# The low halves of the expert weights subtracted on VectorE instead of GpSimd

## The chip, the core and the metric

The kernel runs on one core of a Trainium2 chip. Its time is the device time of one execution in microseconds (us). Three executions took 453.1, 453.2 and 453.44 us; the median is 453.2 us. Beside them stands one execution with the hardware profiler on, from which every row below comes.

The engines are TensorE (PE in the profile; PEld are its weight loads), VectorE (DVE), ScalarE (ACT), GpSimd (POOL) and SyncE (SP), which here only issues DMAs. Each works through its own instructions in order. An instruction may wait for semaphores, and everything behind it on that engine waits with it.

## The reference

The inputs are `x` of 4 batches of 512 tokens with 512 numbers each, two matrices per batch (`fside`, 512x512, and `ctx`, 512x256), and the weights of 8 experts. The reference does two things, each added to `x`:

```
x = x + quant_expert(layernorm(x), fside[b], ctx[b])     # int8-rounded products, one "expert" per batch
x = x + mixture(layernorm(x), router, gate, up, down)    # 8 experts, the best 2 per token

quant_linear(x, w):  s = sqrt(max|x| by column / max|w| by column)
                     xs, ws = x / s, w * s
                     scales = max| . | by row / 127
                     out = round(xs / scale) @ round(ws / scale).T * both scales
quant_expert(x, w1, w2): gate, up = split(quant_linear(x, w1));  quant_linear(silu(gate) * up, w2)
mixture: softmax of x @ router, top 2 per token; for those experts down(silu(gate(x)) * up(x)), weighted
```

The products of the mixture are computed from 16-bit halves: each expert weight is split into a high half (float16) and a low half (bfloat16), where low = weight - high.

## The kernel before

The kernel has two parts with a barrier between them.

The **first part** takes the four batches through the quantised expert, writes the sum back to `out`, normalises it, stores the normalised tokens to DRAM and computes the router's scores. Besides, and without any tie to the batches, it loads the weights of the 8 experts, two experts per batch, and splits them: three matrices per expert (gate, up, down), so six pieces 0 to 5 in each batch and 24 in all. A piece is 128 partitions by 1024 numbers. SyncE loads piece m into one of three staging buffers (`load expert m`), ScalarE writes its high half (`high m`, L567), and GpSimd subtracts to get the low half (`low m`, L340). The next load into the same buffer waits for that subtraction.

The **second part** sorts the tokens by expert and runs 39 tiles of 128 tokens through gather, two matmul stages with the split weights, and a scatter that adds into `out`. It begins when every engine is through the first part.

The order of the first part is written out by hand: one list of step names per engine (`POOL_ORDER`, `DVE_ORDER`, ...). The function `woven` runs over the list in six passes; a step named in `TWO_AHEAD` works on a batch two further on than the pass, one in `ONE_AHEAD` one further on, the others on the pass's own batch. So one pass mixes the end of one batch, the middle of the next and the beginning of the one after. The pieces of the experts are two ahead: they are in passes 1 to 4 alone. In the profile pass 1 is about 0 to 36 us, pass 2 to 79, pass 3 to 128, pass 4 to 176, and passes 5 and 6 to 228.

The steps of one pass, in the order of the work that the prediction follows:

- `gate` (VectorE, L484) scales the gate half of the first product; ScalarE scales the up half and takes the silu (L578, L580); `gate times up` (GpSimd, L377) multiplies them.
- `w2 columns`, `w1 columns`, `a columns`, `x columns` (VectorE, L412) take column maxima of what TensorE has transposed; `ratio 2` and `ratio 1` (L435) divide them; `root 2` and `root 1` (GpSimd, L357) take square roots.
- `smoothing 2` and `smoothing 1` (VectorE, L442, L445) give the factors that TensorE spreads into rows (`rows 2`, `rows 1`, L628). `smooth a` and `smooth x` (VectorE, L472, L466) multiply activations by a row that lies in PSUM; `smooth w2` and `smooth w1` (GpSimd, L370, L366) multiply the weights by a row that ScalarE has copied to SBUF (L530).
- `a scales`, `w2 scales`, `x scales`, `w1 scales` (VectorE) each take a row maximum (L453), a small `scalar_tensor_tensor` of two to four columns with both tensors in SBUF (L455) and a reciprocal (L458).
- ScalarE scales up and rounds (L552), TensorE transposes, ScalarE takes the transposed tiles (L561), TensorE multiplies (L655).
- `product 2` (VectorE, L495) takes the second product out of PSUM, `residual` (GpSimd, L384) adds it to `x` in four pieces, `moments 2` (VectorE, L399) and `deviation 2` (GpSimd, L346 to L351) give mean and spread, `normalise 2` (ScalarE, L520) writes the normalised tokens. ScalarE then goes on to the up half of the next batch, and the circle is closed.

Of the kernel before, what the change touches and what calls it, by code (L numbers as in the profile page):

```python
# [10 lines left out]
ALU = mybir.AluOpType  # L11
# [17 lines left out]

SP_ORDER = ["load x", "load expert 0", "load expert 1", "load w1", "store x1", "load expert 2", "load expert 3",  # L30
            "load expert 4", "store tokens", "load expert 5", "load x again", "load w2"]
POOL_ORDER = ["deviation 2", "deviation 1", "low 0", "gate times up", "low 1", "root 2", "low 2", "root 1", "smooth w2",
              "low 3", "smooth w1", "low 4", "residual", "low 5"]
DVE_ORDER = ["moments 2", "moments 1", "gate", "w2 columns", "w1 columns", "a columns", "ratio 2", "x columns", "ratio 1",
             "smoothing 2", "smooth a", "smoothing 1", "a scales", "smooth x", "w2 scales", "x scales", "w1 scales",
             "product 2"]
ACT_ORDER = ["high 0", "high 1", "normalise 2", "up and silu", "tokens B", "normalise 1", "high 2", "tokens A",
             "rows 2", "high 3", "rows 1", "a up", "high 4", "scores B", "high 5", "scores A", "w2 up", "a transposed",
             "w2 scale row", "w2 transposed", "x up", "w1 up", "x transposed", "w1 transposed", "w1 scale row"]
# [72 lines left out]
def upto(b, per_batch, j=None):  # L112

    return b * per_batch + (per_batch if j is None else j + 1)
# [6 lines left out]
def block_kernel(nc, x, w1, w2, router_w, gate_w, up_w, down_w, out):  # L121
# [4 lines left out]
    J = T // P  # L126
# [9 lines left out]
    PPB = 3 * EPB  # L136
# [4 lines left out]
    with ExitStack() as ctx:  # L141
# [6 lines left out]
        sem = Signals(nc, ctx)  # L148
# [57 lines left out]
        x1 = tmp("x1", [P, J, D], F32)  # L206
# [8 lines left out]
        ratio = [tmp(f"ratio{k}", [P, n], F32) for k, n in ((0, C), (1, IC))]  # L215
# [13 lines left out]
        def staged(m):  # L229

            return stage[:, m % 3].rearrange("p (c f) -> p c f", c=C if m % 3 < 2 else FC)

        def parts(b, m):

            e = b * EPB + m // 3
            if m % 3 < 2:
                cols = slice(m % 3 * F, (m % 3 + 1) * F)
                return gu_hi[:, e, :, cols], gu_lo[:, e, :, cols]
            return dn_hi[:, e], dn_lo[:, e]
# [79 lines left out]
        def _(pool):  # L319
# [13 lines left out]
            pool.memset(onesb[:], 1.0).then_inc(sem("constants"), 1)  # L333
            pool.memset(zeros[:], 0.0).then_inc(sem("zeroed"), 1)

            def low(m, b):

                hi, lo = parts(b, m)
                pool.wait_ge(sem("hi_done"), upto(b, PPB, m))
                pool.tensor_tensor(lo, staged(m), hi, ALU.subtract).then_inc(sem("lo_done"), 1)  # L340

            def deviation(which, b):


# [34 lines left out]
            def residual(b):  # L379

                pool.wait_ge(sem("x_again"), 16 * upto(b, 1))
                for j in range(J):
# [3 lines left out]
            woven(pool, POOL_ORDER,  # L386
                  {"deviation 1": partial(deviation, 0), "root 1": partial(smoothing_root, 0), "smooth w1": smooth_w1,
                   "root 2": partial(smoothing_root, 1), "gate times up": gate_times_up, "smooth w2": smooth_w2, "residual": residual,
                   "deviation 2": partial(deviation, 1),
                   **{f"low {m}": partial(low, m) for m in range(PPB)}})  # L390

        @block.vector
        def _(dve):
# [82 lines left out]
            def gate(b):  # L476
# [5 lines left out]
                for j in range(J):  # L482
                    bank = ring_h.empty(dve, "product 1", j, b)
                    dve.scalar_tensor_tensor(out=h[:, j, 0:I], in0=bank[:, 0:I], scalar=scale[:, 0, 0, j:j + 1], in1=row_w1[:, 0:I],  # L484
                                             op0=ALU.mult, op1=ALU.mult).then_inc(sem("gate_scaled"), 1)

            def product2(b):
                ring_x.emptied(dve, "w2 scale row", 0, b)
                if not is_first(b):
                    dve.wait_ge(sem("tokens_stored"), 16 * (upto(b, 1) - 1))  # L490
                    ring_q.emptied(dve, "tokens A", 1, b - 1)
                    ring_q.emptied(dve, "tokens B", 1, b - 1)
                for j in range(J):
                    bank = ring_h.empty(dve, "product 2", j, b)
                    dve.scalar_tensor_tensor(out=xn2[:, j], in0=bank, scalar=scale[:, 1, 0, j:j + 1], in1=row_w2[:],  # L495
                                             op0=ALU.mult, op1=ALU.mult).then_inc(ring_h.taken, 1)
# [13 lines left out]
                   "smoothing 2": partial(smoothing, 1), "smooth a": smooth_a,  # L510
                   "a scales": partial(row_scales, 1, 0, av[:], sem("as_ready"), 1),
                   "w2 scales": partial(row_scales, 1, 1, w2_in[:], sem("ds_ready"), 1),
                   "product 2": product2, "moments 2": lambda b: moments(b, 1, x1, sem("x1_ready"), J)})

        @block.scalar
        def _(act):
# [578 lines left out]
```

## Time and profile before

| | |
|---|---|
| median of three executions | 453.2 us (453.1 to 453.44) |
| profiled execution, its own time | 453.71 us |
| its span, first to last instruction | 451.7 us |
| last instruction of the first part (scores, ScalarE) | starts at 227.57 us |
| first instruction of the second part (GpSimd) | 228.60 us |
| busy over the span: PE, DVE, ACT, POOL | 336.2, 218.6, 215.9, 246.5 us |

Busy time is the time in which an engine had an instruction in it, which includes time in which that instruction was held up. What stands in square brackets behind a row of the timeline is the idle time of the engine before it and who ended it.

### The profile page before, as it was taken

To read this page: it belongs to the slowest core of one execution; us is meant where nothing else is said; L and a number is where in the kernel's file an instruction comes from. 1 tells how busy PE (TensorE), PEld (TensorE's weight loads), DVE (VectorE), ACT (ScalarE), POOL (GpSimd) and SP (SyncE) were. 2 spreads that over 40 slices of the span, in tenths; PEclk is the share of its full clock that TensorE was granted. 3 is DMA by queue.
4 is the path that set the end of the run, shared out by engine and by line. 5 is a ranking of instruction groups with operands and counts; after the bars stand their busy time and mean duration, and the time that the engine had idled before them with its cause. 6 is when DMAs were issued, how large, how long until landed. Compare 5 with 4: busy or idle time off the path is not lost. (4 is left out here: it accounts for less than half of the span.)

```text
span 451.7 us, 5849 instructions
## 1 busy us (share of the span) xinstructions
PE 336.2 (74%) x1738; PEld 210.7 (47%) x1738; DVE 218.6 (48%) x450; ACT 215.9 (48%) x394; POOL 246.5 (55%) x247
## 2 busy tenths in 40 slices
PE   0517756686886687785524599999999999999970
PEld 0416443456653574482423355555555555545530
DVE  2574789666983797355049223333333333333320
ACT  3447748844885587642420134443444444444430
POOL 2691596947685596324150425556565656565541
PEclk9855965987586966876555599999999999999995
DMA  8641634556077523500500316575756575655642
GB/s 272 229 158 45 221 147 155 176 202 260 4 238 270 180 102 112 213 0 8 202 24 0 100 23 130 99 134 101 120 115 117 117 119 116 117 119 93 118 51 42
DMA packets 26667, 57.00 MB, mean 126 GB/s; under 512 B 2576, under 2 KB 12816, under 8 KB 24592
## 3 DMA queue, kind: packets, MB, share of 16 engines
q0 software_dynamic: 8816, 20.71, 25.2%
q1 hardware_dynamic: 17824, 35.93, 22.4%
q8 instruction: 16, 0.26, 0.3%
q14 instruction: 11, 0.09, 0.1%
HBM read 37.50 MB, written 19.14 MB: 125 GB/s over the span
## 5 line engine op out<-in xcount | busy, mean ns | idle before, releaser
L1026 PE MATMUL bank_r<-gu_hi,xT 128*128 x312 | 106.5, 383 | 0.0
L801 POOL DMA_INDIRECT out<-y,scatter_at x39 | 61.7, 1583 | 52.3 <-ACT y L972 51.1
L1026 PE MATMUL bank_r<-gu_lo,xT 128*128 x156 | 59.8, 383 | 0.0
L910 DVE SCALAR_TENSOR_TENSOR xT<-bank_t,xT 128x512 f16<-128x512 f32 x39 | 27.0, 692 | 67.4 <-ACT xT L952 62.9
L791 POOL DMA_INDIRECT xg<-tokens,gather_at x39 | 38.5, 986 | 29.3 <-DVE gather_at L900 17.3
L1048 PE MATMUL bank_h<-dn_hi,aT 128*128 x156 | 52.8, 379 | 1.4 <-DVE aT L919 1.4
L972 ACT ACTIVATE y<-bank_h,slot_weight 128x512 f32<-128x512 f32 x39 | 26.8, 687 | 36.8 <-PE bank_h L1048 36.8
L1026 PEld LDWEIGHTS bank_r<-gu_hi,xT 128*128 128x128 f16 x312 | 30.8, 99 | 29.1 <-issue 1.9
L412 DVE TENSOR_REDUCE amax<-bank_t 128x1 f32<-128x512 f32 x48 | 31.2, 684 | 12.3 <-PE bank_t L620 6.1
L340 POOL TENSOR_TENSOR gu_lo<-stage,gu_hi 128x1024 bf16<-128x1024 f32 x16 | 34.0, 2127 | 4.7 <-ACT gu_hi L567 4.7
L952 ACT ACTIVATE xT<-bank_t 128x512 f16<-128x512 f32 x39 | 23.0, 589 | 25.7 <-PE bank_t L1014 25.5
L925 DVE SCALAR_TENSOR_TENSOR gated<-bank_r,gated 128x256 f32<-128x256 f32 x39 | 16.6, 425 | 36.6 <-ACT gated L960 36.6
L960 ACT ACTIVATE gated<-bank_r 128x256 f32<-128x256 f32 x39 | 14.9, 383 | 38.5 <-PE bank_r L1026 37.5
L384 POOL TENSOR_TENSOR x<-x,xn 128x512 f32<-128x512 f32 x16 | 19.8, 1266 | 23.9 <-DVE xn L495 23.9
L1048 PE MATMUL bank_h<-dn_lo,aT 128*128 x78 | 29.6, 379 | 0.0
L690 PE MATMUL bank_t<-identf,w_in 128*128 128x128 f32 x96 | 17.0, 330 | 16.8 <-DMA w_in<-in_fside_BxS2xS 12.8
L1014 PE MATMUL bank_t<-identf,xg 128*128 128x128 f32 x156 | 24.6, 282 | 6.4 <-DMA xg<-tokens,gather_at 6.4
L967 ACT ACTIVATE aT<-bank_q 128x256 f16<-128x256 f32 x39 | 14.9, 383 | 30.0 <-PE bank_q L1037 19.9
L655 PE MATMUL bank_h<-wqT,xqT 128*128 128x512 bf16 x64 | 19.3, 455 | 11.7 <-ACT h L578 10.4
L919 DVE TENSOR_TENSOR aT<-bank_q,aT 128x256 f16<-128x256 f32 x39 | 16.6, 424 | 21.5 <-ACT aT L967 21.5
L1014 PEld LDWEIGHTS bank_t<-identf,xg 128*128 128x128 f32 x156 | 19.7, 145 | 15.0 <-DMA xg<-tokens,gather_at 8.4
L1048 PEld LDWEIGHTS bank_h<-dn_hi,aT 128*128 128x128 f16 x156 | 15.2, 97 | 23.4 <-issue 9.7
(156 smaller groups left out, 663.7 us busy)
## 6 DMA issues: line engine op xcount, KB each, us to landing
x_in<-in_x SPq DMA_DIRECT2D x4, 1024.0 KB, 5.9
stage<-in_L_ffn_gate_proj SPq DMA_DIRECT2D x8, 512.0 KB, 5.9
stage<-in_L_ffn_up_proj SPq DMA_DIRECT2D x8, 512.0 KB, 4.2
w_in<-in_fside_BxS2xS SPq DMA_DIRECT2D x4, 1024.0 KB, 6.4
stage<-in_L_ffn_down_proj SPq DMA_DIRECT2D x8, 512.0 KB, 6.2
x<-in_x SPq DMA_DIRECT2D x4, 1024.0 KB, 5.6
out<-x SPq DMA_DIRECT2D x4, 1024.0 KB, 6.9
tokens<-xn SPq DMA_DIRECT2D x4, 1024.0 KB, 5.4
```

Source lines behind the costliest of these rows:

```text
L340: pool.tensor_tensor(lo, staged(m), hi, ALU.subtract).then_inc(sem("lo_done"), 1)
L384: pool.tensor_tensor(x1[:, j], x1[:, j], xn2[:, j], ALU.add).then_inc(sem("x1_ready"), 1)
L412: dve.tensor_reduce(dst[:, c:c + 1], bank, AX.X, ALU.max, apply_absolute_value=True).then_inc(ring_t.taken, 1)
L655: ins = pe.matmul(bank, lhs[:, c, j * P:(j + 1) * P], rhs[:, c], start=(c == 0), stop=(c == lhs.shape[1] - 1))
L791: pool.indirect_dma_start(out=xg[:, i % XG], out_offset=None, in_=tokens_dram, in_offset=bass.IndirectOffsetOnAxis(ap=gather_at[:, i:i + 1 ...
L801: pool.indirect_dma_start(out=out, out_offset=bass.IndirectOffsetOnAxis(ap=scatter_at[:, i:i + 1], axis=0), in_=y[:, i], in_offset=None, c ...
L910: dve.scalar_tensor_tensor(out=xT[i % 2][:, 1].rearrange("p c t -> p (c t)"), in0=bank_x[:, i % 2], scalar=X_SCALE, in1=xT[i % 2][:, 0].re ...
L952: act.activation(xT[i % 2][:, 0].rearrange("p c t -> p (c t)"), bank_x[:, i % 2], ACT.Copy, scale=X_SCALE).then_inc(sem("x_high"), 1)
L972: act.activation(y[:, i], bank_y[:, i % 2], ACT.Identity, scale=slot_weight[:, i:i + 1]).then_inc(sem("y_taken"), 1)
L1014: ins = pe.transpose(bank_x[:, i % 2, c * P:(c + 1) * P], xg[:, i % XG, c * P:(c + 1) * P], identf[:])
L1026: ins = pe.matmul(bank_gu[:, i % 2], xT[i % 2][:, part, c], rhs[:, cols], start=(c == 0 and n == 0), stop=(c == C - 1 and n == 2))
L1048: ins = pe.matmul(bank_y[:, i % 2], aT[i % 2][:, part, c], rhs[:, cols], start=(c == 0 and n == 0), stop=(c == FC - 1 and n == 2))
```

## The change

The six `low` steps leave `POOL_ORDER` and go into `DVE_ORDER`, and their function moves from the GpSimd block to the VectorE block. The instruction is the same: a `tensor_tensor` subtraction with the staged float32 weights and the float16 high half as inputs, both in SBUF, and a bfloat16 output. Its wait (`hi_done`) and its signal (`lo_done`) are the same. Behind the change line numbers differ by up to 12.

```diff
--- before.py
+++ after.py
@@ -29,11 +29,10 @@
 
 SP_ORDER = ["load x", "load expert 0", "load expert 1", "load w1", "store x1", "load expert 2", "load expert 3",
             "load expert 4", "store tokens", "load expert 5", "load x again", "load w2"]
-POOL_ORDER = ["deviation 2", "deviation 1", "low 0", "gate times up", "low 1", "root 2", "low 2", "root 1", "smooth w2",
-              "low 3", "smooth w1", "low 4", "residual", "low 5"]
-DVE_ORDER = ["moments 2", "moments 1", "gate", "w2 columns", "w1 columns", "a columns", "ratio 2", "x columns", "ratio 1",
-             "smoothing 2", "smooth a", "smoothing 1", "a scales", "smooth x", "w2 scales", "x scales", "w1 scales",
-             "product 2"]
+POOL_ORDER = ["deviation 2", "deviation 1", "gate times up", "root 2", "root 1", "smooth w2", "smooth w1", "residual"]
+DVE_ORDER = ["moments 2", "moments 1", "low 0", "gate", "low 1", "w2 columns", "w1 columns", "a columns", "ratio 2",
+             "x columns", "ratio 1", "low 2", "smoothing 2", "smooth a", "smoothing 1", "low 3", "a scales", "smooth x",
+             "w2 scales", "x scales", "w1 scales", "low 4", "product 2", "low 5"]
 ACT_ORDER = ["high 0", "high 1", "normalise 2", "up and silu", "tokens B", "normalise 1", "high 2", "tokens A",
              "rows 2", "high 3", "rows 1", "a up", "high 4", "scores B", "high 5", "scores A", "w2 up", "a transposed",
              "w2 scale row", "w2 transposed", "x up", "w1 up", "x transposed", "w1 transposed", "w1 scale row"]
@@ -333,12 +332,6 @@
             pool.memset(onesb[:], 1.0).then_inc(sem("constants"), 1)
             pool.memset(zeros[:], 0.0).then_inc(sem("zeroed"), 1)
 
-            def low(m, b):
-
-                hi, lo = parts(b, m)
-                pool.wait_ge(sem("hi_done"), upto(b, PPB, m))
-                pool.tensor_tensor(lo, staged(m), hi, ALU.subtract).then_inc(sem("lo_done"), 1)
-
             def deviation(which, b):
 
 
@@ -386,8 +379,7 @@
             woven(pool, POOL_ORDER,
                   {"deviation 1": partial(deviation, 0), "root 1": partial(smoothing_root, 0), "smooth w1": smooth_w1,
                    "root 2": partial(smoothing_root, 1), "gate times up": gate_times_up, "smooth w2": smooth_w2, "residual": residual,
-                   "deviation 2": partial(deviation, 1),
-                   **{f"low {m}": partial(low, m) for m in range(PPB)}})
+                   "deviation 2": partial(deviation, 1)})
 
         @block.vector
         def _(dve):
@@ -483,6 +475,12 @@
                     bank = ring_h.empty(dve, "product 1", j, b)
                     dve.scalar_tensor_tensor(out=h[:, j, 0:I], in0=bank[:, 0:I], scalar=scale[:, 0, 0, j:j + 1], in1=row_w1[:, 0:I],
                                              op0=ALU.mult, op1=ALU.mult).then_inc(sem("gate_scaled"), 1)
+
+            def low(m, b):
+
+                hi, lo = parts(b, m)
+                dve.wait_ge(sem("hi_done"), upto(b, PPB, m))
+                dve.tensor_tensor(lo, staged(m), hi, ALU.subtract).then_inc(sem("lo_done"), 1)
 
             def product2(b):
                 ring_x.emptied(dve, "w2 scale row", 0, b)
@@ -510,7 +508,8 @@
                    "smoothing 2": partial(smoothing, 1), "smooth a": smooth_a,
                    "a scales": partial(row_scales, 1, 0, av[:], sem("as_ready"), 1),
                    "w2 scales": partial(row_scales, 1, 1, w2_in[:], sem("ds_ready"), 1),
-                   "product 2": product2, "moments 2": lambda b: moments(b, 1, x1, sem("x1_ready"), J)})
+                   "product 2": product2, "moments 2": lambda b: moments(b, 1, x1, sem("x1_ready"), J),
+                   **{f"low {m}": partial(low, m) for m in range(PPB)}})
 
         @block.scalar
         def _(act):
```

On VectorE, the place in the third pass where the smoothing factors are made (L442 is `smoothing`, L472 is `smooth a`, L453 to L458 are `a scales`, L466 is `smooth x`). Before:

```order
L435 SCALAR_TENSOR_TENSOR ratio<-amax,ratio 128x4 [waits clamped0,t_taken]
L442 RECIPROCAL smooth<-smooth 128x2 [waits root1]
L445 TENSOR_TENSOR smooth<-smooth,scale 128x2 [waits smooth1]
L472 TENSOR_TENSOR av<-av,bank_r 128x1024 [waits x_row_filled]
L442 RECIPROCAL smooth<-smooth 128x4 [waits as_ready,root0]
L453 TENSOR_REDUCE rmax<-av 128x4 [waits as_ready]
L455 SCALAR_TENSOR_TENSOR scale<-rmax,level 128x4 [waits row_max10]
L458 RECIPROCAL inv<-scale 128x4 [waits row_max10]
L466 TENSOR_TENSOR xn<-xn,bank_r 128x1024 [waits x_row_filled]
```

After the change:

```order
L427 SCALAR_TENSOR_TENSOR ratio<-amax,ratio 128x4 [waits clamped0,t_taken]
L483 TENSOR_TENSOR dn_lo<-stage,dn_hi 128x1024 [waits hi_done]
L434 RECIPROCAL smooth<-smooth 128x2 [waits root1]
L437 TENSOR_TENSOR smooth<-smooth,scale 128x2 [waits smooth1]
L464 TENSOR_TENSOR av<-av,bank_r 128x1024 [waits x_row_filled]
L434 RECIPROCAL smooth<-smooth 128x4 [waits as_ready,root0]
L483 TENSOR_TENSOR gu_lo<-stage,gu_hi 128x4x256 [waits hi_done]
L445 TENSOR_REDUCE rmax<-av 128x4 [waits as_ready]
L447 SCALAR_TENSOR_TENSOR scale<-rmax,level 128x4 [waits row_max10]
L450 RECIPROCAL inv<-scale 128x4 [waits row_max10]
L458 TENSOR_TENSOR xn<-xn,bank_r 128x1024 [waits x_row_filled]
```

Two subtractions (L483) now stand there: `low 2` between `ratio 1` and `smoothing 2`, and `low 3` between `smoothing 1` and `a scales`.

Further down VectorE's list in the same pass, at the end of `w1 scales` and around `product 2` (L495, after the change L493). Before:

```order
L455 SCALAR_TENSOR_TENSOR scale<-rmax,level 128x2 [waits row_max01]
L458 RECIPROCAL inv<-scale 128x2 [waits row_max01]
L495 SCALAR_TENSOR_TENSOR xn<-bank_h,scale,row_w 128x512 [waits q_taken,h_filled,tokens_stored,x_row_taken]
L495 SCALAR_TENSOR_TENSOR xn<-bank_h,scale,row_w 128x512 [waits h_filled] x3
L399 BN_STATS stats<-x 128x6 [waits x1_ready] x4
L401 COPY hold_v<-stats 128x1 [waits stats1]
L406 BN_AGGR mv<-stats 128x2 [waits shift1]
```

After the change:

```order
L447 SCALAR_TENSOR_TENSOR scale<-rmax,level 128x2 [waits row_max01]
L450 RECIPROCAL inv<-scale 128x2 [waits row_max01]
L483 TENSOR_TENSOR gu_lo<-stage,gu_hi 128x4x256 [waits hi_done]
L493 SCALAR_TENSOR_TENSOR xn<-bank_h,scale,row_w 128x512 [waits q_taken,h_filled,tokens_stored,x_row_taken]
L493 SCALAR_TENSOR_TENSOR xn<-bank_h,scale,row_w 128x512 [waits h_filled] x3
L483 TENSOR_TENSOR dn_lo<-stage,dn_hi 128x1024 [waits hi_done]
L391 BN_STATS stats<-x 128x6 [waits x1_ready] x4
L393 COPY hold_v<-stats 128x1 [waits stats1]
```

`low 4` now stands ahead of `product 2` and `low 5` between it and `moments 2`.

On GpSimd, from `smooth w2` (L370) to `deviation 2` (L346 on) of the third pass, `residual` being L384. Before, beginning with `root 1`'s end:

```order
L359 TENSOR_SCALAR smooth<-smooth 128x4 [waits root0]
L370 TENSOR_TENSOR w_in<-w_in,row_s 128x1024 [waits w_row_taken]
L340 TENSOR_TENSOR gu_lo<-stage,gu_hi 128x4x256 [waits hi_done]
L366 TENSOR_TENSOR w_in<-w_in,row_s 128x1024 [waits w_row_taken]
L366 TENSOR_TENSOR w_in<-w_in,row_s 128x1024
L340 TENSOR_TENSOR gu_lo<-stage,gu_hi 128x4x256 [waits hi_done]
L384 TENSOR_TENSOR x<-x,xn 128x512 [waits h_taken,x_again]
L384 TENSOR_TENSOR x<-x,xn 128x512 [waits h_taken] x3
L340 TENSOR_TENSOR dn_lo<-stage,dn_hi 128x1024 [waits hi_done]
L346 TENSOR_SCALAR rstd<-mv 128x4 [waits moments1]
L347 TENSOR_SCALAR shift<-mv 128x4
```

After the change (`smooth w2` is L363, `smooth w1` L359, `residual` L377, `deviation 2` L339 on):

```order
L352 TENSOR_SCALAR smooth<-smooth 128x4 [waits root0]
L363 TENSOR_TENSOR w_in<-w_in,row_s 128x1024 [waits w_row_taken]
L359 TENSOR_TENSOR w_in<-w_in,row_s 128x1024 [waits w_row_taken]
L359 TENSOR_TENSOR w_in<-w_in,row_s 128x1024
L377 TENSOR_TENSOR x<-x,xn 128x512 [waits h_taken,x_again]
L377 TENSOR_TENSOR x<-x,xn 128x512 [waits h_taken] x3
L339 TENSOR_SCALAR rstd<-mv 128x4 [waits moments1]
L340 TENSOR_SCALAR shift<-mv 128x4
```

The three subtractions between and behind these steps are gone, and nothing else has moved.

## Rows read from the trace of the kernel before

**Rows 1.** Stage: stretch, us; busy us (count) of PE, PEld, DVE, ACT, POOL; clock, DMA, GB/s.

```profile
0.00:200.00 200.00, 129.90 (x670) 94.43 (x670) 134.43 (x261) 125.75 (x212) 125.67 (x114) 0.76 0.48 168
```

**Rows 2.** Group of the page: line, operation, names and shapes, count; busy, mean ns.

```profile
L412 DVE TENSOR_REDUCE amax<-bank_t 128x1 f32<-128x512 f32 x48 | 31.2, 684 | 12.3 <-PE bank_t L620 6.1
```

**Rows 3.** Timeline of VectorE, fourth pass; columns: start us, us, engine, line, operation.

```profile
143.21 0.48 DVE L484 SCALAR_TENSOR_TENSOR h<-bank_h,scale,row_w 128x256 f32<-128x256 f32 x1 [1.22 <-PE bank_h L655]
...
145.64 0.44 DVE L421 SCALAR_TENSOR_TENSOR amax<-amax,ones 128x2 f32<-128x2 f32 x1
...
156.05 0.16 DVE L435 SCALAR_TENSOR_TENSOR ratio<-amax,ratio 128x4 f32<-128x4 f32 x1
...
156.32 0.18 DVE L445 TENSOR_TENSOR smooth<-smooth,scale 128x2 f32<-128x2 f32 x1
...
157.02 1.22 DVE L472 TENSOR_TENSOR av<-av,bank_r 128x1024 f32<-128x1024 f32 x1 [0.53 <-PE bank_r L628]
...
158.39 0.18 DVE L442 RECIPROCAL smooth<-smooth 128x4 f32<-128x4 f32 x1
...
160.31 2.35 DVE L466 TENSOR_TENSOR xn<-xn,bank_r 128x1024 f32<-128x1024 f32 x2
...
164.06 0.48 DVE L455 SCALAR_TENSOR_TENSOR scale<-rmax,level 128x4 f32<-128x4 f32 x1
...
165.90 0.96 DVE L455 SCALAR_TENSOR_TENSOR scale<-rmax,level 128x2 f32<-128x2 f32 x1
...
168.21 0.74 DVE L455 SCALAR_TENSOR_TENSOR scale<-rmax,level 128x2 f32<-128x2 f32 x1
...
172.24 1.41 DVE L495 SCALAR_TENSOR_TENSOR xn<-bank_h,scale,row_w 128x512 f32<-128x512 f32 x2
...
175.64 1.96 DVE L399 BATCH_NORM_STATS2 stats<-x 128x6 f32<-128x512 f32 x3
```

**Rows 4.** Timeline of GpSimd, fourth pass.

```profile
144.79 1.27 POOL L377 TENSOR_TENSOR av<-h 128x512 f32<-128x512 f32 x1 [3.06 <-ACT h L580]
...
156.29 1.02 POOL L357 TENSOR_TENSOR smooth<-ratio,power 128x4 f32<-128x4 f32 x1 [0.59 <-DVE ratio L435]
...
157.76 2.35 POOL L370 TENSOR_TENSOR w_in<-w_in,row_s 128x1024 f32<-128x1024 f32 x1
...
160.08 2.13 POOL L340 TENSOR_TENSOR gu_lo<-stage,gu_hi 128x1024 bf16<-128x1024 f32 x1
...
162.16 4.68 POOL L366 TENSOR_TENSOR w_in<-w_in,row_s 128x1024 f32<-128x1024 f32 x2
...
166.78 2.15 POOL L340 TENSOR_TENSOR gu_lo<-stage,gu_hi 128x1024 bf16<-128x1024 f32 x1
...
173.13 4.96 POOL L384 TENSOR_TENSOR x<-x,xn 128x512 f32<-128x512 f32 x4 [4.20 <-DVE xn L495]
...
178.06 2.13 POOL L340 TENSOR_TENSOR dn_lo<-stage,dn_hi 128x1024 bf16<-128x1024 f32 x1
...
180.27 0.23 POOL L346 TENSOR_SCALAR rstd<-mv 128x4 f32<-128x4 f32 x1
```

**Rows 5.** Timeline of ScalarE: third and fourth pass, end of the first part.

```profile
136.24 2.92 ACT L520 ACTIVATE xn<-x,shift,rstd 128x512 f32<-128x512 f32 x4
...
182.23 2.93 ACT L520 ACTIVATE xn<-x,shift,rstd 128x512 f32<-128x512 f32 x4 [0.56 <-POOL shift L351]
...
227.57 0.18 ACT L591 ACTIVATE scores<-bank_q 128x16 f32<-128x16 f32 x1 [1.60 <-PE bank_q L673]
```

**Rows 6.** Timeline of VectorE, third pass.

```profile
113.62 2.35 DVE L466 TENSOR_TENSOR xn<-xn,bank_r 128x1024 f32<-128x1024 f32 x2 [1.91 <-PE bank_r L628]
...
117.37 0.85 DVE L455 SCALAR_TENSOR_TENSOR scale<-rmax,level 128x4 f32<-128x4 f32 x1
```

**Rows 7.** Timeline of VectorE, first and second pass.

```profile
17.12 1.13 DVE L421 SCALAR_TENSOR_TENSOR amax<-amax,ones 128x4 f32<-128x4 f32 x1
...
59.20 0.63 DVE L435 SCALAR_TENSOR_TENSOR ratio<-amax,ratio 128x4 f32<-128x4 f32 x1
```

## The prediction

> **What bounds the kernel now.** I read busy time by stage first. In the first 200 us, all of it first part, no engine is full: VectorE is busy 134 us, GpSimd 126, ScalarE 126, TensorE 130 [rows 1]. So a chain through several engines bounds it, and the reader is to find which links hold it. The second part can't start before the last scores at 227.57 [rows 5], and the change touches nothing in it, so every microsecond by which the first part grows or shrinks goes into the time.
>
> Next I read the timelines of VectorE and GpSimd side by side over the fourth pass. The chain leaves the last `gate` instruction at 143.69 (143.21 plus 0.48), runs through the column maxima to `ratio 1` at 156.05, `smooth a` at 157.02, `smoothing 1` at 158.39, `smooth x` at 160.31 and the scales to `product 2` at 172.24 [rows 3]. In those rows VectorE hardly waits for anyone: 0.53 us before `smooth a`, nothing before `smooth x` and `product 2`. From there it goes through `residual` on GpSimd (173.13 to 178.09), `moments 2` and `deviation 2` (180.27) [rows 4] to `normalise 2`, which in this pass waited for exactly that (0.56 us at 182.23) [rows 5]. So between `gate` and `product 2` VectorE itself is the critical engine, and GpSimd is not, except for `residual` and `deviation 2`.
>
> The third thing to see is that some tiny VectorE instructions take long. A `scalar_tensor_tensor` of four columns takes 0.16 us (156.05), but 0.44 at 145.64, 0.96 at 165.90 and 0.74 at 168.21 [rows 3]. Their ends are 146.08, 166.86 and 168.95; GpSimd's running products end at 146.06, 166.84 and 168.93 [rows 4]. These instructions, which read two tensors from SBUF, were held until GpSimd's instruction was over. `smooth a`, whose second input is a PSUM row, ran 1.22 us beside a GpSimd product from 157.76 on, unhindered [rows 3, 4]. A moved subtraction reads two tensors from SBUF.
>
> The Trainium skill ("SBUF — State Buffer", section "Who interferes with whom") says that a VectorE instruction with two SBUF inputs contends with a GpSimd instruction that reads SBUF, and that the later of the two blocks fully until the other ends. The three ends above agree to 0.02 us; that GpSimd is held by VectorE in the same way no row here shows, since those VectorE instructions are too short.
>
> **What one subtraction costs.** GpSimd takes 2.13 us for one (160.08) [rows 4], and all 24 go from it. On VectorE the trace shows none. The nearest row is `smooth a`, a `tensor_tensor` over the same 1024 columns, with 1.22 us [rows 3]; upwards GpSimd's 2.13 is the far end; downwards half of 1.22, 0.6. I take 1.2, since it is the same engine, operation and length.
>
> **The change step by step, in the fourth pass**, in the trace's own times, with no shift carried in:
>
> - `low 1` behind `gate`: 1.2 us from 143.69. Up to 145.64 there are 1.95 us, in which two maxima of 0.68 [rows 2, 3] ran, so about 0.6 was idle and is filled; and the 0.28 that the instruction at 145.64 was held goes, as GpSimd's product is then over. Left: 1.2 − 0.6 − 0.3 = +0.3.
> - `low 2` ahead of `smoothing 2`: +1.2, nothing to fill. Sum 1.5. (`root 1` may be held behind it, but is wanted only at `smoothing 1`, which is later.)
> - `low 3` behind `smoothing 1`, now at 159.9. GpSimd's `smooth w2` starts 0.74 behind the start of `smooth a` (157.76 against 157.02), now 159.26, and ends 161.6 (2.35 long) [rows 3, 4]. `low 3` waits for that: 161.6 to 162.8. It is always hit, as both hang on the same rows from TensorE. `smooth w1`, whose row is there by then, is held until 162.8, and its first half (half of 4.68) lasts to 165.1. The maximum of `a scales` runs beside it, but its small instruction is held to 165.1; with the reciprocal `smooth x` starts at about 165.4 instead of 160.31: +5.1.
> - Behind it the small instructions at 164.06, 165.90 and 168.21 no longer meet GpSimd, which has no `low 3` and `low 4` and is through with `smooth w1`: they took 0.48, 0.96 and 0.74 for 0.16 each, so −1.7. Sum 3.4.
> - `low 4` ahead of `product 2`: +1.2. Sum 4.6. TensorE and ScalarE hang on `a scales` and `w2 scales` and are no later than that.
> - `low 5` behind `product 2`: it waits for the piece of `residual` that is running (up to 1.24, a quarter of 4.96) and takes 1.2, then `moments 2` starts. Against that, `deviation 2` had stood behind GpSimd's own `low 5` until 180.19 [rows 4], some 0.9. Counted from the start of `product 2`: `residual` starts at 0.9 and has three pieces done at 4.6, `low 5` ends at 5.8, four statistics at 0.65 (1.96 for three) and the small rest of `moments 2` end at about 9.0, `deviation 2` takes 2.0 (180.27 to 182.23): 11.0. Before, `normalise 2` started at 10.0 (182.23 − 172.24) [rows 3 to 5]: +1.0.
>
> Fourth pass: 4.6 + 1.0 = +5.6.
>
> **Third pass.** The same, with two differences. `smooth x` had waited 1.91 us for TensorE [rows 6], which takes up part of the delay, and `smooth w1` starts later: I get +3.9 at `smooth x`. Held time that goes is 0.7 (117.37) [rows 6] and 0.6 (as at 168.21); with `low 4`, 3.9 − 1.3 + 1.2 = +3.8. `low 5` costs nothing here: ScalarE makes two high halves before `normalise 2`, which started at 136.24 [rows 5], 11.1 behind `product 2`, so 11.0 is covered, by 0.1. `low 0` must now wait on VectorE, with `gate` queued behind it, for the first high half of the next batch; `gate`'s results are wanted only when `normalise 2` is over, so this is covered too, narrowly.
>
> **Second pass.** Its `low 1` meets the silu products on GpSimd, by my reading nearly at the same moment: between +0.3 and +1.5, I take +0.9. `ratio 1` had been held 0.47 (59.20) [rows 7]: −0.5. The rest as in the fourth pass without `low 5`: 1.2 + 3.6 − 1.7 + 1.2 = 4.3. Sum +4.7.
>
> **First pass.** Held time goes, about 1 us at 17.12 [rows 7] and some more in the scales, and `deviation 1`, `root 1` and then `gate` (behind `low 0`) are held in turn. Between −1 and +1.5; I take 0. Passes 5 and 6 have no subtractions.
>
> SyncE's loads wait for `lo_done`: the signals of `low 0`, `low 1` come sooner or as before, those of `low 2`, `low 4`, `low 5` some us later, with a load and then a high half behind them that are wanted a good part of a pass later. I cost them at nothing; if one were late, ScalarE would wait in order, at 1 to 2 us a pass.
>
> Sum: 0 + 4.7 + 3.8 + 5.6 = +14.1. The profiled execution took 453.71 by its own time (span 451.7), so 467.8; it lies 0.5 above the median, so the forecast is 467.3 us. If a subtraction took 0.6 the three passes would lose three or four times 0.6 less each, about 6; at 2.13 about 10 more, which I hold to be far.
>
> **Rivals.**
>
> 1. Subtractions are not held by GpSimd, as a `tensor_tensor` may not be what was held. For it: at 156.32 a `tensor_tensor` with two SBUF tensors took 0.18 beside GpSimd's `root 1`, running since 156.29 for 1.02 [rows 3, 4]; but that one reads four columns and is soon through with reading. Then `low 3` doesn't wait: 3.3 + 0.3 in the fourth pass, 2.0 in the third, 3.0 in the second: +8.6, 461.8 us.
> 2. The subtractions fall into VectorE's idle time, 66 of 200 us [rows 1], and only the gains are left: held time of 1.0 at 17.12 and 0.5 at 59.20 [rows 7], five waits for a subtraction like that of 0.6 at 168.21 (two in the first pass, one in each other), and 0.9 of `deviation 2` in the fourth: 5.4 less, 447.8 us. Against it: the idle time lies at `gate`, and the list puts four of six subtractions between `gate` and `product 2`, where rows 3 show next to none.
> 3. GpSimd wins when both want the same moment, and keeps on through both halves of `smooth w1` before `low 3` runs: 3.7 more in the second and fourth pass, about 475 us. Against it: the instruction at 164.06 ended at 164.54, between the two halves that start at 162.16 and last 4.68, so a waiting VectorE gets in [rows 3, 4].
>
> The Trainium skill ("GPSIMD Engine Reference", section "Engine selection") sends elementwise work on a tile to VectorE, as GpSimd takes about twice as long for two inputs; 2.13 against 1.22 agrees. By that rule alone the change gains. It prices the instruction and not its place, and is rival 2.
>
> **How the numbers follow.** Forecast 0.67; rival 1, 0.17; rival 3, 0.07; rival 2, 0.05; delays mostly swallowed by slack that I don't see, within a few us of before, 0.04, half of it no change. The range holds the forecast with its passes off by 1 to 2 us each and rival 1: 460.0 to 471.5. Faster or slower count from 0.2% (0.9 us), about what a measurement here can tell from none: faster 0.05, the same 0.02, slower 0.93.
>
> **What would show it.** In the profile after: VectorE subtractions of 1.2 us where they run free, and `low 3` lasting about 2.9, ending 1.2 behind `smooth w2`; the small instruction of `a scales` held until the first half of `smooth w1` ends; those of `x scales` at 0.16; more than 11 us in place of 10 from `product 2` to `normalise 2` in pass 4; passes 2 to 4 longer by 4 to 6 us, the second part unchanged. I am wrong if `low 3` takes 1.2 beside a running `smooth w2`, or if `product 2` starts no later against `gate` than before.

## The result, and the profile after

The changed kernel takes 465.11 us (median of four runs, 461.31 to 466.87) against 453.28 of the kernel before: a ratio of 1.025 with a 95% interval of 1.0183 to 1.0316. The forecast was 467.3 with a range of 460 to 471.5, on the side of slower. A second comparison, later and of five rounds, gave 464.1 against 451.72, ratio 1.0266 (1.0218 to 1.0315). By the medians the change costs 11.8 us in the first comparison and 12.4 in the second, where the forecast had added 14.1.

The profiled execution took 466.87 by its own time (span 465.2), 13.2 more than that of before (453.71); it is the longest of the four, so the stretches below add up to more than the medians differ by. All of the difference is in the first part: from the last scores to the end of the span it is 224.26 us (465.2 − 240.94) where it was 224.13 [rows 5]. First the busy time of the first 200 us, with the columns of [rows 1]; then the group of subtractions on the page (line, operation, shapes, count; busy us, mean ns; idle time ahead and its cause).

```profile
0.00:200.00 200.00, 121.55 (x599) 88.86 (x607) 154.12 (x269) 121.53 (x201) 82.83 (x86) 0.74 0.45 161
```

```profile
L483 DVE TENSOR_TENSOR gu_lo<-stage,gu_hi 128x1024 bf16<-128x1024 f32 x16 | 23.3, 1457 | 5.2 <-ACT gu_hi L566 5.0
```

VectorE is busy 19.7 us more in those 200 us and GpSimd 42.8 less, and the first part ends later all the same. One subtraction costs 1.46 us on average, holds included, where GpSimd took 2.13 [rows 4]: cheaper by itself, but it was moved from a place where nobody waited for it into VectorE's part of the chain.

The time by stage, each from the starts and ends of instructions (the fourth pass goes from the end of `gate`, 143.69, to `product 2`, 172.24, in [rows 3], and from 151.90 to 184.18 in the rows below):

| stretch | before | after | difference | forecast |
|---|---|---|---|---|
| start to the last `gate` of the first group | 49.28 | 48.53 | −0.75 | 0 |
| `gate` to `product 2`, pass 2 | 26.84 | 32.63 | +5.8 | +4.7 |
| the same, pass 3 | 30.27 | 34.55 | +4.3 | +3.8 |
| the same, pass 4 | 28.55 | 32.28 | +3.7 | +4.6 |
| `product 2` to the next `gate`, two passes | 37.30 | 36.19 | −1.1 | 0 |
| `product 2` to `normalise 2`, pass 4 | 9.99 | 10.60 | +0.6 | +1.0 |
| `normalise 2` of pass 4 to the last scores | 45.34 | 46.16 | +0.8 | 0 |

The sum is +13.4, the shift of the last scores (227.57 to 240.94). Now VectorE in the fourth pass, as in [rows 3] (start us, us, engine, line, operation):

```profile
151.41 0.49 DVE L476 SCALAR_TENSOR_TENSOR h<-bank_h,scale,row_w 128x256 f32<-128x256 f32 x1 [0.38 <-PE bank_h L654]
151.81 1.22 DVE L483 TENSOR_TENSOR gu_lo<-stage,gu_hi 128x1024 bf16<-128x1024 f32 x1
...
154.26 0.16 DVE L413 SCALAR_TENSOR_TENSOR amax<-amax,ones 128x2 f32<-128x2 f32 x1
...
164.39 0.16 DVE L427 SCALAR_TENSOR_TENSOR ratio<-amax,ratio 128x4 f32<-128x4 f32 x1
164.47 1.22 DVE L483 TENSOR_TENSOR dn_lo<-stage,dn_hi 128x1024 bf16<-128x1024 f32 x1
...
165.79 0.16 DVE L437 TENSOR_TENSOR smooth<-smooth,scale 128x2 f32<-128x2 f32 x1
166.48 1.22 DVE L464 TENSOR_TENSOR av<-av,bank_r 128x1024 f32<-128x1024 f32 x1 [0.53 <-PE bank_r L627]
...
168.12 2.53 DVE L483 TENSOR_TENSOR gu_lo<-stage,gu_hi 128x1024 bf16<-128x1024 f32 x1
...
171.81 1.07 DVE L447 SCALAR_TENSOR_TENSOR scale<-rmax,level 128x4 f32<-128x4 f32 x1
...
173.01 2.32 DVE L458 TENSOR_TENSOR xn<-xn,bank_r 128x1024 f32<-128x1024 f32 x2
...
176.73 0.16 DVE L447 SCALAR_TENSOR_TENSOR scale<-rmax,level 128x4 f32<-128x4 f32 x1
...
178.24 0.16 DVE L447 SCALAR_TENSOR_TENSOR scale<-rmax,level 128x2 f32<-128x2 f32 x1
...
179.75 0.16 DVE L447 SCALAR_TENSOR_TENSOR scale<-rmax,level 128x2 f32<-128x2 f32 x1
...
183.05 1.21 DVE L483 TENSOR_TENSOR gu_lo<-stage,gu_hi 128x1024 bf16<-128x1024 f32 x1
184.18 1.41 DVE L493 SCALAR_TENSOR_TENSOR xn<-bank_h,scale,row_w 128x512 f32<-128x512 f32 x2
...
187.57 2.30 DVE L483 TENSOR_TENSOR dn_lo<-stage,dn_hi 128x1024 bf16<-128x1024 f32 x1
189.80 2.46 DVE L391 BATCH_NORM_STATS2 stats<-x 128x6 f32<-128x512 f32 x4
```

GpSimd beside it, as in [rows 4]:

```profile
145.75 1.11 POOL L339 TENSOR_SCALAR rstd<-mv 128x4 f32<-128x4 f32 x1 [0.90 <-DVE mv L398]
...
164.63 1.93 POOL L350 TENSOR_TENSOR smooth<-ratio,power 128x4 f32<-128x4 f32 x1 [4.00 <-DVE ratio L427]
...
167.22 2.35 POOL L363 TENSOR_TENSOR w_in<-w_in,row_s 128x1024 f32<-128x1024 f32 x1 [0.34 <-ACT row_s L529]
170.30 4.88 POOL L359 TENSOR_TENSOR w_in<-w_in,row_s 128x1024 f32<-128x1024 f32 x2 [0.73 <-ACT row_s L529]
185.06 5.94 POOL L377 TENSOR_TENSOR x<-x,xn 128x512 f32<-128x512 f32 x4 [9.88 <-DVE xn L493]
192.82 0.23 POOL L339 TENSOR_SCALAR rstd<-mv 128x4 f32<-128x4 f32 x1 [1.81 <-DVE mv L398]
```

And the ends of both stretches on ScalarE, as in [rows 5]:

```profile
194.78 2.92 ACT L519 ACTIVATE xn<-x,shift,rstd 128x512 f32<-128x512 f32 x4 [1.05 <-POOL shift L344]
...
240.94 0.18 ACT L590 ACTIVATE scores<-bank_q 128x16 f32<-128x16 f32 x1 [2.14 <-PE bank_q L672]
```

`low 1`, `low 2` and `low 4` (151.81, 164.47, 183.05) take 1.22. `low 3` takes 2.53: `smooth w2` runs from 167.22 to 169.57, and the subtraction ends 1.08 behind it. The small instruction at 171.81 ends at 172.88, with the first half of `smooth w1` (which ends at 172.86, the pair at 175.18). From `gate` to `smooth x` it is 21.11 us where it was 16.62, +4.5; then the held instructions are gone (0.16 at 176.73, 178.24 and 179.75), and `low 4` adds its 1.2. VectorE in the third pass shows the same two holds, the second of them twice as long (they end at 119.68, 1.08 behind `smooth w2`, and at 122.97, with the first half of `smooth w1` at 122.95):

```profile
117.13 2.55 DVE L483 TENSOR_TENSOR gu_lo<-stage,gu_hi 128x1024 bf16<-128x1024 f32 x1 [0.30 <-ACT gu_hi L566]
...
120.84 2.13 DVE L447 SCALAR_TENSOR_TENSOR scale<-rmax,level 128x4 f32<-128x4 f32 x1
```

GpSimd is held in turn, which no row of before shows: `root 1`, 1.02 us in [rows 4], takes 1.93 at 164.63, beside `low 2`, and the first step of a deviation, 0.23 there, takes 1.11 at 145.75, where it meets `low 0` (145.58 to 146.77). The four pieces of `residual` take 5.94 for 4.96, while `low 5` in turn waits for one of them (2.30).

The second pass grew most. VectorE and GpSimd there:

```profile
48.45 1.22 DVE L483 TENSOR_TENSOR gu_lo<-stage,gu_hi 128x1024 bf16<-128x1024 f32 x1
...
50.90 1.14 DVE L413 SCALAR_TENSOR_TENSOR amax<-amax,ones 128x2 f32<-128x2 f32 x1
...
65.11 2.54 DVE L483 TENSOR_TENSOR gu_lo<-stage,gu_hi 128x1024 bf16<-128x1024 f32 x1 [0.24 <-ACT gu_hi L566]
...
68.81 1.06 DVE L447 SCALAR_TENSOR_TENSOR scale<-rmax,level 128x4 f32<-128x4 f32 x1
```

```profile
48.47 3.56 POOL L370 TENSOR_TENSOR av<-h 128x512 f32<-128x512 f32 x2 [7.03 <-ACT h L579]
...
64.21 2.35 POOL L363 TENSOR_TENSOR w_in<-w_in,row_s 128x1024 f32<-128x1024 f32 x1 [0.74 <-ACT row_s L529]
66.80 5.37 POOL L359 TENSOR_TENSOR w_in<-w_in,row_s 128x1024 f32<-128x1024 f32 x2 [0.24 <-ACT row_s L529]
```

`low 1` meets the silu products (two take 3.56, where one takes 1.27 in [rows 4]), and the small instruction at 50.90 waits for their rest, as it did before (1.17 us at 50.55). Between `gate` and `ratio 1` the pass went from 10.55 to 12.6 us, of which the forecast had 0.4. The rest shows on TensorE, in the transposes that VectorE's maxima read. The kernel after (idle time ahead of a group and its cause in brackets), and one row of before:

```profile
50.41 1.16 PE L689 MATMUL bank_t<-identf,w_in 128*128 128x128 f32 x8 [1.53 <-DVE amax L404]
...
54.87 1.94 PE L619 MATMUL bank_t<-identf,av 128*128 128x128 f32 x8
```

```profile
54.09 1.16 PE L620 MATMUL bank_t<-identf,av 128*128 128x128 f32 x8 [0.28 <-DVE amax L412]
```

The stretch from 53 to 58 us by engine, before and after (columns as in [rows 1], the granted clock is third from the end):

```profile
53.00:58.00 5.00, 3.97 (x29) 2.74 (x27) 4.56 (x12) 1.11 (x2) 2.02 (x4) 1.00 0.33 105
```

```profile
53.00:58.00 5.00, 4.96 (x22) 4.06 (x23) 3.90 (x10) 0.40 (x1) 0.00 (x0) 0.50 0.00 0
```

The granted clock there is 0.50, the 1.2 GHz level, where it was 1.00, and eight transposes of `av` take 1.94 us for 1.16. TensorE had before it waited 1.53 us, and then 1.30, for maxima that stood behind `low 1`; in the kernel before these two waits were 0.44 and 1.33, so only the first has grown.

One stretch grew shorter by the clock. From `product 2` to the next `gate`, nearly all of the −1.1 is in the third pass, where TensorE's second half of the first product (eight matmuls) went through at the 2.4 GHz level (granted clock 1.00) and before at the 1.2 GHz level (0.50). Before, and then after:

```profile
139.57 3.60 PE L655 MATMUL bank_h<-wqT,xqT 128*128 128x512 bf16 x8 [3.63 <-ACT h L578]
```

```profile
149.47 1.90 PE L654 MATMUL bank_h<-wqT,xqT 128*128 128x512 bf16 x8 [3.63 <-ACT h L577]
```

### The profile page after: what moved, and what is told of

It reads as the page before. It is cut to its first block and busy times, and to the rows that moved or that the text cites. A ratio compares the mean times of both kernels' runs of the same rounds, so it can differ in the third digit from the quotient of the medians.

```text
span 465.2 us, 5823 instructions
## 1 busy us (share of the span) xinstructions
PE 336.1 (72%) x1712; PEld 214.6 (46%) x1738; DVE 246.9 (53%) x474; ACT 217.1 (47%) x394; POOL 208.5 (45%) x223
## 5 line engine op out<-in xcount | busy, mean ns | idle before, releaser
L1025 PE MATMUL bank_r<-gu_lo,xT 128*128 x144 | 54.8, 381 | 0.0
L377 POOL TENSOR_TENSOR x<-x,xn 128x512 f32<-128x512 f32 x16 | 22.8, 1457 | 39.7 <-DVE xn L493 39.7
L404 DVE TENSOR_REDUCE amax<-bank_t 128x1 f32<-128x512 f32 x48 | 31.4, 686 | 10.6 <-PE bank_t L619 6.7
L1047 PE MATMUL bank_h<-dn_lo,aT 128*128 x72 | 27.3, 379 | 0.0
L350 POOL TENSOR_TENSOR smooth<-ratio,power 128x4 f32<-128x4 f32 (+1 forms) x8 | 10.5, 1314 | 37.2 <-DVE ratio L427 37.2
L654 PE MATMUL bank_h<-wqT,xqT 128*128 128x512 bf16 x60 | 17.3, 430 | 13.4 <-ACT h L577 11.8
L483 DVE TENSOR_TENSOR gu_lo<-stage,gu_hi 128x1024 bf16<-128x1024 f32 x16 | 23.3, 1457 | 5.2 <-ACT gu_hi L566 5.0
```

Source lines behind the costliest of these rows:

```text
L377: pool.tensor_tensor(x1[:, j], x1[:, j], xn2[:, j], ALU.add).then_inc(sem("x1_ready"), 1)
L404: dve.tensor_reduce(dst[:, c:c + 1], bank, AX.X, ALU.max, apply_absolute_value=True).then_inc(ring_t.taken, 1)
L483: dve.tensor_tensor(lo, staged(m), hi, ALU.subtract).then_inc(sem("lo_done"), 1)
L654: ins = pe.matmul(bank, lhs[:, c, j * P:(j + 1) * P], rhs[:, c], start=(c == 0), stop=(c == lhs.shape[1] - 1))
L1025: ins = pe.matmul(bank_gu[:, i % 2], xT[i % 2][:, part, c], rhs[:, cols], start=(c == 0 and n == 0), stop=(c == C - 1 and n == 2))
L1047: ins = pe.matmul(bank_y[:, i % 2], aT[i % 2][:, part, c], rhs[:, cols], start=(c == 0 and n == 0), stop=(c == FC - 1 and n == 2))
```

## Experiments

The first four kernels start from the kernel before and move only some of the six subtractions, to the places that they have in the changed kernel. Since two engines then count them, `lo_done` becomes one semaphore for each staging buffer; this part of the edit is the same in all four, and was not run by itself. Of the order lists only the neighbours of a moved step are shown:

```diff
-                    sp.wait_ge(sem("lo_done"), upto(b, PPB, m) - 3)
+                    sp.wait_ge(sem(f"lo_done{m % 3}"), upto(b, EPB, m // 3) - 1)
...
-                pool.tensor_tensor(lo, staged(m), hi, ALU.subtract).then_inc(sem("lo_done"), 1)
+                pool.tensor_tensor(lo, staged(m), hi, ALU.subtract).then_inc(sem(f"lo_done{m % 3}"), 1)
...
+                dve.tensor_tensor(lo, staged(m), hi, ALU.subtract).then_inc(sem(f"lo_done{m % 3}"), 1)
```

**Pieces 0 and 1 alone**, the two around `gate`.

```diff
 POOL_ORDER:
-    "low 0", "gate times up", "low 1", "root 2"
+    "gate times up", "root 2"
 DVE_ORDER:
-    "gate", "w2 columns"
+    "low 0", "gate", "low 1", "w2 columns"
```

> Pieces 0 and 1 alone on VectorE, 2 to 5 stay on GpSimd. Both theories (H: the subtraction and GpSimd's instructions hold each other; L: only the length of a subtraction on VectorE counts) expect the subtraction of piece 0 covered by ScalarE's work before the gate, and that of piece 1 to cost 0.3 us in the third and fourth pass and about 1 us in the second: 453.3 + 1.6 = 455 us. If 0 is not covered: 457 us or more.

454.68 against 452.31 us, ratio 1.0049 (1.0016 to 1.0081), as expected. `gate` to `product 2` takes 27.79, 30.18 and 30.19 in passes 2 to 4, which is +0.95, −0.1 and +1.6. The 1.6 of pass 4, where 0.3 was expected, is open.

**Pieces 2 and 4 alone**, which ran free in the changed kernel.

```diff
 POOL_ORDER:
-    "root 2", "low 2", "root 1"
+    "root 2", "root 1"
...
-    "smooth w1", "low 4", "residual"
+    "smooth w1", "residual"
 DVE_ORDER:
-    "ratio 1", "smoothing 2"
+    "ratio 1", "low 2", "smoothing 2"
...
-    "w1 scales", "product 2"
+    "w1 scales", "low 4", "product 2"
```

> Pieces 2 and 4 alone on VectorE, where GpSimd is idle or waits for VectorE anyway. Each costs 1.2 us in passes 2 to 4; about 0.6 us a pass that VectorE's small instructions were held by GpSimd's subtractions 2 and 4 goes. H and L alike: 3 x (2.4 - 0.6) = +5.4, 458.7 us; 454 if other engines have slack there that I don't see.

454.87, ratio 1.0086 (1.0048 to 1.0124): slower, by some 3.9 us, with the expected 5.4 (1.012) just inside the interval. The first pass gave 2.1 back (its `gate` ends at 47.21 for 49.28). Passes 2 to 4 are longer by 0.7, 1.3 and 3.0 us from `gate` to `product 2`: together 5.0 where 5.4 was expected, though not evenly. So two unhindered subtractions a pass cost, on average, about what they take less the holds that go.

**Piece 3 alone**, which separates the forecast from its first rival.

```diff
 POOL_ORDER:
-    "smooth w2", "low 3", "smooth w1"
+    "smooth w2", "smooth w1"
 DVE_ORDER:
-    "smoothing 1", "a scales"
+    "smoothing 1", "low 3", "a scales"
```

> Piece 3 alone on VectorE, where GpSimd's product for w2 is running. H: the subtraction is held 1.3 us and lasts 2.5, and the small instruction of the a scales is held behind the first half of the w1 product for another 1 to 2 us, of which later small instructions give back about 0.8: +2.5 in each of passes 2 to 4, 453.3 + 7.5 = 461 us. L: the subtraction lasts 1.2 and costs that in the second and fourth pass and next to nothing in the third: 456 us.

458.78, ratio 1.013 (1.0077 to 1.0183): holding (1.017) lies inside, the free subtraction (1.006) outside. The three passes are longer by 2.4, 2.5 and 2.7. VectorE and then GpSimd in the second pass of this kernel:

```profile
61.00 2.54 DVE L488 TENSOR_TENSOR gu_lo<-stage,gu_hi 128x1024 bf16<-128x1024 f32 x1
...
64.71 1.06 DVE L452 SCALAR_TENSOR_TENSOR scale<-rmax,level 128x4 f32<-128x4 f32 x1
...
69.61 1.28 DVE L452 SCALAR_TENSOR_TENSOR scale<-rmax,level 128x4 f32<-128x4 f32 x1
```

```profile
60.11 2.35 POOL L367 TENSOR_TENSOR w_in<-w_in,row_s 128x1024 f32<-128x1024 f32 x1
...
62.91 5.17 POOL L363 TENSOR_TENSOR w_in<-w_in,row_s 128x1024 f32<-128x1024 f32 x2 [0.44 <-ACT row_s L534]
68.74 2.13 POOL L337 TENSOR_TENSOR gu_lo<-stage,gu_hi 128x1024 bf16<-128x1024 f32 x1 [0.67 <-ACT gu_hi L571]
```

`low 3` ends at 63.54, 1.08 behind `smooth w2` (62.46), as in the full change. The instruction at 69.61 ends with GpSimd's `low 4` (70.87 to 70.89): with piece 4 still on GpSimd, this hold stays.

**Piece 5 alone**, which meets `residual`.

```diff
 POOL_ORDER:
-    "residual", "low 5"
+    "residual"
 DVE_ORDER:
-    "product 2"
+    "product 2", "low 5"
```

> Piece 5 alone on VectorE, between product 2 and moments 2. H: it lasts 2.3 us, held by one piece of the residual, delays moments 2 by about 1.9 and takes 0.9 from the way of deviation 2; ScalarE covers it in passes 2 and 3, not in pass 4: +0.6 to +1.0, 454.1 us. L: 1.2 - 0.9 = +0.3 at the most, 453.5 us.

454.76, ratio 1.0069 (1.0038 to 1.0099), some 3.1 us: more than either theory said. The step itself is as the full change has it, 10.62 from `product 2` to `normalise 2`. The rest lies in `gate` to `product 2` of pass 4 (31.25 for 28.55), where both groups of 16 score matmuls took 3.42 us (one of them 1.85 before), and after `normalise 2` (47.94 to the last scores, for 45.34). Against that, the same stretch of pass 3 is 1.7 shorter, with both groups at 1.85 (3.42 before). No edited step stands in these stretches, and they moved by 2.7 and 1.7 us with the time of the score matmuls. Why TensorE is at one level or the other there is open, and a difference of 1 or 2 us between stretches of two kernels is weak evidence unless rows show the wait.

**All pieces, `low 3` moved** from behind `smoothing 1` to behind the scales of w1.

```diff
 DVE_ORDER (of the changed kernel):
-    "smoothing 1", "low 3", "a scales", "smooth x", "w2 scales", "x scales", "w1 scales", "low 4"
+    "smoothing 1", "a scales", "smooth x", "w2 scales", "x scales", "w1 scales", "low 3", "low 4"
```

> All six on VectorE as in the changed kernel, but piece 3 moved behind the w1 scales, where GpSimd is idle; as many VectorE instructions as before the move. H: piece 3 lasts 1.2 instead of 2.5; the small instruction of the a scales is held little; that of the w2 scales is held about 1 us again by the w1 product: 1 to 1.5 us less in each of passes 2 to 4, some 4 us below the changed kernel (about 461 where that has 465). L: no change against the changed kernel.

462.51 against 452.24, ratio 1.0236 (1.0171 to 1.0301): in time not to be told from the changed kernel, so the 4 us that were expected back are not seen. VectorE in the second pass:

```profile
66.43 0.58 DVE L447 SCALAR_TENSOR_TENSOR scale<-rmax,level 128x4 f32<-128x4 f32 x1
...
71.10 0.83 DVE L447 SCALAR_TENSOR_TENSOR scale<-rmax,level 128x4 f32<-128x4 f32 x1
...
78.10 2.34 DVE L483 TENSOR_TENSOR gu_lo<-stage,gu_hi 128x1024 bf16<-128x1024 f32 x2
```

`low 3` and `low 4` now take 1.2 each, and the hold is gone from them; but it comes back at the scales of a and w2 (0.58 and 0.83 for 0.16). The three stretches sum to 97.0 us where they were 99.5 in the changed kernel and 85.7 before. So of the 13.8 that they lost, 11.4 stay. Pass by pass it is −1.2, −2.2 and +1.0, where −1 to −1.5 was expected in each; that the 2.4 come from the place of `low 3` is supported by the rows and not shown by the times.

**All pieces, GpSimd only writes.** `smooth w1` and `smooth w2` set their tiles to 0.5 in place of multiplying: the smoothing of the weights is left out.

```diff
-                    pool.tensor_tensor(rows, rows, spread(row_s1[:], [P, J // 2, D], 1), ALU.mult).then_inc(sem("ws_ready"), 1)
+                    pool.memset(rows, 0.5).then_inc(sem("ws_ready"), 1)
...
-                pool.tensor_tensor(w2_in[:], w2_in[:], spread(row_s2[:], [P, J, I], 1), ALU.mult).then_inc(sem("ds_ready"), 1)
+                pool.memset(w2_in[:], 0.5).then_inc(sem("ds_ready"), 1)
```

> All six on VectorE as in the changed kernel; GpSimd's two products for the smoothed weights w1 and w2 are replaced by memsets of a constant over the same tiles, with the same waits and signals (this part of the computation is left out). They write SBUF and read none of it. H: piece 3 lasts 1.2 beside them and the small instruction of the a scales 0.16: 2.2 us less in the second and fourth pass, 2.7 in the third, some 7 us below the changed kernel (about 458). If a write holds VectorE too: half of that or less. L: no change against the changed kernel.

455.19, ratio 1.008 (1.0035 to 1.0125), about 8 below the changed kernel. Second pass, VectorE and then GpSimd:

```profile
63.23 1.23 DVE L483 TENSOR_TENSOR gu_lo<-stage,gu_hi 128x1024 bf16<-128x1024 f32 x1 [0.24 <-ACT gu_hi L566]
...
65.61 0.16 DVE L447 SCALAR_TENSOR_TENSOR scale<-rmax,level 128x4 f32<-128x4 f32 x1
```

```profile
62.31 0.95 POOL L363 MEMSET w_in<- 128x1024 f32 x1 [0.72 <-ACT row_s L529]
64.91 1.84 POOL L359 MEMSET w_in<- 128x1024 f32 x2 [1.65 <-ACT row_s L529]
```

The clean row is 65.61: beside GpSimd's two writes (64.91 to 66.75; it lies within the first) it takes 0.16, where the changed kernel had 1.06. The other two passes have the same (0.16 at 114.02 and at 161.71, each within a single write). `low 3` tells less, since the first write was nearly over when it began. And a write takes 0.95 us where the product took 2.35, so a part of the 8 us may be GpSimd's shorter work and not the hold.

**The kernel before, GpSimd's `low 5` behind the deviations**, a try at a version better than both, as `deviation 2` had stood behind it. The step also moves from `TWO_AHEAD` to `ONE_AHEAD`, so that it works on the same batch as before.

```diff
 POOL_ORDER:
-    "deviation 2", "deviation 1", "low 0"
+    "deviation 2", "deviation 1", "low 5", "low 0"
...
-    "residual", "low 5"
+    "residual"
```

> The kernel before, all six on GpSimd, with piece 5 moved from behind the residual to behind the two deviations of the next pass. In the fourth pass deviation 2 then starts 0.9 us sooner, and nothing else was seen to cover it: 452.4 us. If TensorE or ScalarE takes its place: 453.3, no change.

451.38 against 452.24, ratio 0.9993 (0.9958 to 1.0027): no measurable change, though `product 2` to `normalise 2` in pass 4 went from 9.99 to 9.28.

**Both kernels again**, unedited, on another chip.

> The kernel before, unchanged, as a control: the ratio to itself is 1.000, and its interval tells what difference this comparison can see. By the traces so far the spread of some 1% comes from TensorE, whose 16 score matmuls of one half batch take 1.85 us in some profiles and 3.42 in others: a new trace should have other passes at 3.42 than the first one (there: both halves in the third pass, one in the fourth), and from gate to product 2 be up to 1.6 us apart in those passes.

> The changed kernel, unchanged, in five rounds beside the kernel before on the same chip: 1.025 to 1.03 times its time, some 12 to 13 us. If the sum of the parts run alone (+2.4, +2.6, +6.5, +2.5 us) holds: 14 us, 1.031.

The kernel before gave a ratio of 0.9998 (0.9969 to 1.0028) to itself, the changed one 1.0266. Its three stretches were 32.63, 34.54 and 32.30, as in the first profile to 0.02. The kernel before repeated its score matmuls as well (3.42 and 3.42 in pass 3, 1.85 and 3.42 in pass 4). I had expected other passes to be the slow ones; that was wrong, in these passes the pattern came again with the program. The three stretches of the kernel before came again to within 0.02 to 0.42 us (27.26, 30.50 and 28.57). From 53 to 58 us the clock was 0.50 again in the changed kernel, but 0.81 in the one before, where it had been 1.00.

The four parts add up to a ratio of 1.033, with some 0.8% of uncertainty if their half widths are added in squares, against 1.0266: the difference is within it, so the parts agree with the whole. This sum counts four times whatever the separate semaphores cost, which no run shows.

## Why the prediction was right, point by point

- **What bounds.** VectorE being the critical engine between `gate` and `product 2` held: two unhindered subtractions there cost about their own length on average (pieces 2 and 4), and that each of them became cheaper (2.13 to 1.22) didn't save the whole. Rival 2, the idle time, is refuted.
- **A subtraction takes 1.2**: 1.22 wherever it runs free (151.81, 164.47, 183.05).
- **`low 3` waits for `smooth w2`, and `a scales` for `smooth w1`**: shown in three passes (2.54, 2.55, 2.53) and by piece 3 alone, which refutes rival 1. The size was off: +5.1 at `smooth x` in pass 4 was +4.5, and +3.9 in pass 3 was +4.6 (23.38 for 18.78 from `gate`). `low 3` waited 1.3 (2.53 less 1.22) and not 1.7: `smooth w2` started 0.74 behind `smooth a` as forecast, but `low 3` itself began 1.64 behind it, where I had 1.4, and ended 1.08 behind `smooth w2`, where I had 1.2. `low 1` cost 0.1 up to `ratio 1` (12.36 to 12.49 us) where I had 0.3.
- **Rival 3** didn't come: `low 3` got in ahead of `smooth w1` in every pass. But GpSimd didn't want that moment: the forecast had the row of `smooth w1` there by then, and in pass 4 GpSimd still waited 0.73 us for it (170.30). What speaks against rival 3 is the small instruction at 171.81, which got in between the two halves of `smooth w1`, as in the row that the prediction had cited against it.
- **Stalls that go**: as forecast, the three later small instructions that had been held take 0.16 (176.73, 178.24, 179.75).
- **`low 5`**: it waited for a piece of `residual` and ended 5.7 behind the start of `product 2` (5.8 forecast). But `moments 2` was over at 8.55 (the end of its last instruction, 192.73, less 184.18) where I had 9.0. Thus +0.6 and not +1.0, and 10.6 us where I had said more than 11. In pass 3 `low 5` was covered, as forecast: `deviation 2` was over at 144.85, and ScalarE was through with its two high halves only at 146.24.
- **Pass 2**, the step that failed most, by 1.1: I had `low 1` at +0.9 and `ratio 1` at −0.5. The stretch to `ratio 1` grew by 2.05. Up to the end of the small instruction at 50.90 it grew by 1.1 (3.51 us from `gate` for 2.44), near the +0.9, and the hold of `ratio 1` went as forecast; the remaining 1.4 is VectorE's maxima waiting for TensorE's transposes, which went at the lower level there. That the longer wait behind `low 1` brings that level on is supported and not shown: pieces 0 and 1 alone had the same wait of 1.53 and a clock of 0.67 in that window; piece 3 alone, with `low 1` on GpSimd, a wait of 0.44 and 1.00. In that window all five traces with `low 1` on VectorE have a clock of 0.50 to 0.67, and all six with it on GpSimd 0.81 to 1.00. But the clock fell at times with a wait of 0.44 too, and for less long: the kernel before gave 1.00 once and 0.81 once.
- **Passes 1 and 3**: −0.75 lies within what I had (−1 to +1.5), and +4.3 is 0.5 above my 3.8. The stretches from `product 2` to `gate` (−1.1, with the eight matmuls that took 1.90 for 3.60) and the last passes (+0.8, where the score matmuls took 6.49 and 4.25 for 5.86 and 3.92) I had at nothing: TensorE's clock was no term of the sum. They nearly cancel.

So the sum of +14.1 came out at +13.2 in the profiled execution and at 11.8 to 12.4 by the medians, with its largest errors, +1.1, −1.1 and −0.9, of opposite sign. The mechanism is what was right; that the errors cancel to a microsecond or two is luck.

## What to carry to other kernels

Price a move between engines by who is waited for at the place it lands, not by the instruction's length: 2.13 us off the chain became 1.22 on it, and the time rose by 2.5 to 2.7%. Where VectorE and GpSimd both read SBUF, put their timelines against each other and ask of each moved instruction what it will stand beside; a hold that is avoided at one place (`low 3` moved back) may return at the next. The parts of such a change can be run one at a time, and then show which of them costs most; here it was the one that stood beside a GpSimd product.

## What the runs showed of the hardware

- The hold goes both ways. GpSimd's `root 1` went from 1.02 to 1.93 us and four pieces of `residual` from 4.96 to 5.94 when a subtraction on VectorE stood beside them. The Trainium skill ("SBUF — State Buffer", section "Who interferes with whom") says that the later of the two waits; the trace now agrees for both engines.
- It isn't always for the whole instruction. At 165.79 a `tensor_tensor` of VectorE with two SBUF inputs took 0.16 us in the middle of GpSimd's four-column `root 1` (164.63 to 166.56), whose operands are four columns.
- A GpSimd instruction that only writes did not hold VectorE: an instruction of VectorE with two SBUF inputs took 0.16 us beside one of two `memset`s that took 1.84 together, and so in all three passes of that run.
- VectorE gets in between two GpSimd instructions that follow each other: the small one at 171.81 ended between the halves of `smooth w1`, after 1.07 us; in pass 3 such a one took 2.13.
